# The mixer's scan: windows of 512 tokens, feeds by GpSimd, states turned to tokens and scaled by ScalarE

**Profile.** How to read it: one execution, slowest core, us unless ns; L and a number is a source line. 1 busy time by engine, 2 the same in 40 slices (tenths; PEclk the granted TensorE clock), 3 DMA queues, 4 the chain that set the end, 5 groups by cost and what they waited for, 6 DMA issues and landing times. The chain is left out here.

```text
span 3509.4 us, 54191 instructions
## 1 busy us (share of the span) xinstructions
PE 3219.2 (92%) x19963; PEld 1867.9 (53%) x19965; DVE 2442.7 (70%) x3724; ACT 1778.0 (51%) x3121; POOL 2757.4 (79%) x1205
## 2 busy tenths in 40 slices
PE   5786577749999999999999999999999999998998
PEld 2233223326555555555555555555555555554898
DVE  5898689876776676667666666666666766664564
ACT  3432243225555555555665566555555555555454
POOL 1785067509999999999999999999999999997333
PEclk9888789869999999999999999999999999999999
DMA  1331133120000000000000000000000000000000
GB/s 26 126 108 54 28 120 114 54 59 25 1 4 4 1 4 1 4 1 4 4 1 4 1 10 7 4 4 1 4 1 4 1 4 2 1 1 19 22 23 12
DMA packets 61424, 76.45 MB, mean 22 GB/s; under 512 B 7274, under 2 KB 48820, under 8 KB 61108
## 3 DMA queue, kind: packets, MB, share of 16 engines
q1 hardware_dynamic: 59362, 72.71, 6.5%
q10 hardware_dynamic: 1810, 0.37, 0.1%
HBM read 66.24 MB, written 6.82 MB: 21 GB/s over the span
## 5 line engine op out<-in xcount | busy, mean ns | idle before, releaser
L1555 POOL TENSOR_TENSOR den_g<-den_g,p 128x1024 f32<-128x1024 f32 x888 | 2117.1, 2384 | 143.1 <-ACT p L1477 28.5
L1630 DVE TENSOR_REDUCE quarters<-psum 128x1 f32<-128x512 f32 x2004 | 1291.4, 686 | 649.1 <-PE psum L1006 605.3
L1477 ACT ACTIVATE p<-psum 128x512 f32<-128x512 f32 x2048 | 1084.7, 600 | 385.7 <-PE psum L1354 344.2
L1367 PE MATMUL psum<-p,v 128*64 128x512 f32 x4096 | 922.8, 592 | 0.0
L1367 PEld LDWEIGHTS psum<-p,v 128*64 128x64 f32 x4096 | 293.3, 137 | 581.9 <-issue 506.9
L1006 PE MATMUL psum<-k_main,q_main 64*128 64x512 f32 x2048 | 449.6, 424 | 6.9 <-DVE quarters L1013 5.6
L1354 PE MATMUL psum<-row_shift,row_ones 64*128 64x512 f32 x2048 | 416.8, 390 | 0.0
L1354 PE MATMUL psum<-q_main,k_main 64*128 64x512 f32 x2048 | 413.8, 392 | 2.7 <-PEq L1146 2.7
L1354 PE MATMUL psum<-q_main,k_rest 64*128 64x512 f32 x2048 | 415.7, 390 | 0.0
L1354 PE MATMUL psum<-q_rest,k_main 64*128 64x512 f32 x2048 | 415.4, 390 | 0.0
L737 POOL TENSOR_TENSOR seen<-state,c_sb 128x2048 f32<-128x2048 f32 x64 | 285.4, 4460 | 71.9 <-DVE state L684 62.9
(11 more groups left out here) (285 smaller groups left out, 3349.5 us busy)
## 6 DMA issues: line engine op xcount, KB each, us to landing
c_sb<-bc_rows SPq DMA_DIRECT2D x64, 512.0 KB, 3.5
work<-bc_rows SPq DMA_DIRECT2D x32, 512.0 KB, 4.8
resid<-in_resid SPq DMA_DIRECT2D x8, 256.0 KB, 3.6
x_mid<-resid SPq DMA_DIRECT2D x8, 256.0 KB, 2.6
residual<-x_mid SPq DMA_DIRECT2D x8, 256.0 KB, 5.0
x<-x_mid SPq DMA_DIRECT2D x8, 256.0 KB, 2.7
out<-mixed SPq DMA_DIRECT2D x8, 256.0 KB, 2.3
xa<-x_mid SPq DMA_DIRECT2D x4, 256.0 KB, 3.5
```

What stands on the lines that cost most here:

```text
L1367: last = nc.tensor.matmul(o_bank[hi(h), :], vv[:, kt, hi(h)], p[:, u % LIVE, h, :], start=(kt == 0), stop=(kt == KT - 1))
L1477: nc.scalar.activation(p[:, u % LIVE, h, :], bank_of["score", u, h], ACT.Exp, scale=float(DH) ** -0.5).then_inc(p_ready, 1)
L1555: nc.gpsimd.tensor_tensor(sums, first, src, ALU.add).then_inc(added_g, 1)
L1630: nc.vector.reduce_max(quarters[:, to % 2, h, n:n + 1], bank_of["max", u, h], X_AXIS).then_inc(max_read, 1)
```

**Old kernel.**

- median of 3 runs: 3508.34 us (3506.7 to 3512.48)
- the profiled execution: 3511.21 us, span 3509.4 us
- scan stage of the first sequence: 97.8 to 326.3 us
- busy over the span: PE 92%, DVE 70%, ACT 51%, POOL 79%
- granted clock of TensorE, mean: 0.962

**Computes.**

```python
delta = jax.nn.softplus(x @ Wd1.T @ Wd2_w.T + Wd2_b)
Bm = x @ WB.T
Cm = x @ WC.T
def step(h, inp):
    x_l, d_l, B_l, C_l = inp
    A_bar = jnp.exp(d_l[:, :, None] * A)
    h = A_bar * h + (d_l * x_l)[:, :, None] * B_l[:, None, :]
    y_l = jnp.einsum('ben,bn->be', h, C_l)
    return (h, y_l)
...
y = y + x * W_D
y = y * jax.nn.silu(skip)
```

**Change tried.** The scan goes through 64 items, 4 windows of 512 tokens by 16 states. GpSimd makes the feeds of both halves in one instruction, from a row of B that a DMA spreads, and copies the last state of each window into `carry`. ScalarE writes the decays to PSUM (two pairs of banks), and VectorE scans from there. TensorE turns each block of 128 channels by 128 tokens, so that tokens lie on partitions; ScalarE takes the turned states out of PSUM with C as its per-partition scale, and TensorE adds the products in PSUM with the identity. Once per window VectorE drains the sum to SBUF, TensorE turns it back, and VectorE multiplies it by the gate. `pick`, the split of B and C in `bc`, and the loads of C are gone; the rows of B and C stay in `rows`, and C is turned to tokens once per sequence.

```diff
-        pick = ph.sbuf("pick", [64, 2 * N, P], F32R)
...
-            for c in range(CHUNKS):
-                cols = cols_of(c, BANK)
-                dve.wait_ge(bcd_psum, c + 1)
-                st.link(nc.vector.tensor_copy(bc[:, cols], banks(psum, c, parts=64)))
-                nc.vector.tensor_tensor(bc[32:64, cols], psum[32:64, c * BANK:(c + 1) * BANK],
-                                        bc[32:64, cols].bitcast(F32), ALU.subtract).then_inc(bc_done, 1)
...
+    items = [(w, n) for w in range(WINDOWS) for n in range(N)]
+    FED, STATES, SCALED, ROWS = 3, 3, 3, 4
+    decay_bank = lambda i, h: banks(psum, 2 * (i % 2) + h)
+    turn_bank = lambda j: banks(psum, 4 + j)
+    sum_bank = lambda j: banks(psum, 6 + j)
+    half = lambda bank, k: bank[:, k * E:(k + 1) * E]
+    cols_of = lambda w: slice(w * WINDOW, (w + 1) * WINDOW)
+
+    DRAINED_BEHIND, TURNED_BACK_BEHIND, GATED_BEHIND = 2, 3, 4
+    last_of = lambda w: N * (w + 1) - 1
+        b_sb = work[:].rearrange("p t d -> p (t d)").rearrange("p (s k) -> p s k", s=ROWS)
+        fed = su.sbuf("fed", [P, FED, EH, WINDOW])
+        state = su.sbuf("state", [P, STATES, EH, WINDOW])
+        scaled = su.sbuf("scaled", [P, SCALED, BLOCKS, E])
+        y = su.sbuf("y", [P, BLOCKS, E])
+        c_of = su.sbuf("c_of", [P, TILES, 2 * N])
+        zeros = su.sbuf("zeros", [P, BANK], BF16)
+        (cleared, c_turned, c_copied, a_ready, fed_ready, scanned, carried, turned, taken, summed, drained, turned_back,
+         gated) = (su.sem(s) for s in (
+            "cleared c_turned c_copied a_ready fed_ready scanned carried turned taken summed drained turned_back gated").split())
+        b_loaded = [su.sem(f"b_loaded{k}") for k in range(ROWS)]
+        carries = N * (WINDOWS - 1)
+                for i, (w, n) in enumerate(items):
+                    if i >= ROWS:
+                        sp.wait_ge(fed_ready, i - ROWS + 1)
+                    sp.dma_start(b_sb[:, i % ROWS, :],
+                                 bc_rows[n, cols_of(w)].unsqueeze(0).to_broadcast([P, WINDOW])).then_inc(b_loaded[i % ROWS], 16)
+
+            @block.gpsimd
+            def _(pool):
+                nc.gpsimd.memset(zeros[:], 0.0).then_inc(cleared, 1)
+
+                def keep_last(i):
+
+                    if 0 <= i < carries:
+                        n = items[i][1]
+                        pool.wait_ge(scanned, EH * (i + 1))
+                        nc.gpsimd.tensor_copy(carry[:, n, :].unsqueeze(2), state[:, i % STATES, :, WINDOW - 1:WINDOW]).then_inc(carried, 1)
+
+                for i, (w, n) in enumerate(items):
+                    pool.wait_ge(b_loaded[i % ROWS], 16 * (i // ROWS + 1))
+                    if i >= FED:
+                        pool.wait_ge(scanned, EH * (i - FED + 1))
+                    nc.gpsimd.tensor_tensor(fed[:, i % FED], dx[:, :, cols_of(w)],
+                                            b_sb[:, i % ROWS, :].unsqueeze(1).to_broadcast([P, EH, WINDOW]), ALU.mult).then_inc(fed_ready, 1)
+                    keep_last(i - 2)
+                for i in range(len(items) - 2, len(items)):
+                    keep_last(i)
+
+            @block.scalar
+            def _(act):
+                def decays(i):
+                    if i >= len(items):
+                        return
+                    w, n = items[i]
+                    for h in range(EH):
+                        if i >= 2:
+                            act.wait_ge(scanned, EH * (i - 2) + h + 1)
+                        nc.scalar.activation(decay_bank(i, h), delta[:, h, cols_of(w)], ACT.Exp,
+                                             scale=decay[:, h, n:n + 1]).then_inc(a_ready, 1)
+
+                decays(0)
+                decays(1)
+                act.wait_ge(c_turned, 1)
+                nc.scalar.copy(c_of[:].rearrange("p t k -> p (t k)"), sum_bank(1)).then_inc(c_copied, 1)
+                act.wait_ge(c_copied, 1)
+                for i, (w, n) in enumerate(items):
+                    decays(i + 2)
+                    if i >= SCALED:
+                        act.wait_ge(summed, i - SCALED + 1)
+                    for j in range(2):
+                        act.wait_ge(turned, 2 * i + j + 1)
+                        for k in range(2):
+                            block_ = 2 * j + k
+                            last = nc.scalar.activation(scaled[:, i % SCALED, block_, :], half(turn_bank(j), k), ACT.Copy,
+                                                        scale=c_of[:, w * BLOCKS + block_, N + n:N + n + 1])
+                        last.then_inc(taken, 1)
+
+            @block.vector
+            def _(dve):
+                def drain(w):
+                    dve.wait_ge(summed, last_of(w) + 1)
+                    if w:
+                        dve.wait_ge(turned_back, EH * w)
+                    for j in range(2):
+                        nc.vector.tensor_copy(y[:, 2 * j:2 * j + 2, :].rearrange("p b e -> p (b e)"), sum_bank(j)).then_inc(drained, 1)
+
+                def pass_gate(w):
+                    for h in range(EH):
+                        dve.wait_ge(turned_back, EH * w + h + 1)
+                        nc.vector.tensor_tensor(dx[:, h, cols_of(w)], turn_bank(h), gate[:, h, cols_of(w)], ALU.mult).then_inc(gated, 1)
+
+                for i, (w, n) in enumerate(items):
+                    for h in range(EH):
+                        dve.wait_ge(a_ready, EH * i + h + 1)
+                        dve.wait_ge(fed_ready, i + 1)
+                        if i >= STATES:
+                            dve.wait_ge(turned, 2 * (i - STATES + 1))
+                            dve.wait_ge(carried, min(i - STATES + 1, carries))
+                        nc.vector.tensor_tensor_scan(state[:, i % STATES, h, :], decay_bank(i, h), fed[:, i % FED, h, :],
+                                                     carry[:, n, h:h + 1] if w else 0.0, ALU.mult, ALU.add).then_inc(scanned, 1)
+                    for v in range(WINDOWS - 1):
+                        if i == last_of(v) + DRAINED_BEHIND:
+                            drain(v)
+                        if i == last_of(v) + GATED_BEHIND:
+                            pass_gate(v)
+                drain(WINDOWS - 1)
+                pass_gate(WINDOWS - 1)
+                dve.wait_ge(gated, EH * WINDOWS)
+                for t in range(TILES):
+                    last = nc.tensor.transpose(sum_bank(1)[:, t * 2 * N:(t + 1) * 2 * N], rows[:, t * P:(t + 1) * P], ident[0:2 * N, 0:2 * N])
+                last.then_inc(c_turned, 1)
+
+                def turn(i):
+                    pe.wait_ge(scanned, EH * (i + 1))
+                    for j in range(2):
+                        if i:
+                            pe.wait_ge(taken, 2 * (i - 1) + j + 1)
+                        for v in range(WINDOWS - 1):
+                            if i == last_of(v) + TURNED_BACK_BEHIND + 1:
+                                pe.wait_ge(gated, EH * v + j + 1)
+                        for k in range(2):
+                            at = (2 * j + k) * P
+                            for h in range(EH):
+                                last = nc.tensor.transpose(half(turn_bank(j), k)[:, h * P:(h + 1) * P], state[:, i % STATES, h, at:at + P], ident[:])
+                        last.then_inc(turned, 1)
+
+                def begin_sums(w):
+
+                    if w:
+                        pe.wait_ge(drained, 2 * w)
+                    else:
+                        pe.wait_ge(c_copied, 1)
+                        pe.wait_ge(cleared, 1)
+                    for j in range(2):
+                        nc.tensor.matmul(sum_bank(j), zeros[:, 0:P], zeros[:], start=True, stop=False)
+                        for k in range(2):
+                            at = w * WINDOW + (2 * j + k) * P
+                            for h in range(EH):
+                                nc.tensor.matmul(half(sum_bank(j), k)[:, h * P:(h + 1) * P], xcT[:, h, at:at + P], w_d_diag[:, h, :],
+                                                 start=False, stop=False)
+
+                def add(i):
+                    w, n = items[i]
+                        begin_sums(w)
+                    for j in range(2):
+                        pe.wait_ge(taken, 2 * i + j + 1)
+                        for k in range(2):
+                            last = nc.tensor.matmul(half(sum_bank(j), k), ident[:], scaled[:, i % SCALED, 2 * j + k, :],
+                                                    start=False, stop=(n == N - 1 and k == 1))
+                    last.then_inc(summed, 1)
+
+                def turn_back(w, i):
+                    pe.wait_ge(drained, 2 * (w + 1))
+                        pe.wait_ge(taken, 2 * i + h + 1)
+                        for k in range(BLOCKS):
+                            last = nc.tensor.transpose(turn_bank(h)[:, k * P:(k + 1) * P], y[:, k, h * P:(h + 1) * P], ident[:])
+                        last.then_inc(turned_back, 1)
+
+                for i in range(len(items)):
```

(126 more changed lines are left out.)

**Predicted.** VectorE bounded the scan stage before; TensorE and ScalarE would bound it after, at about 3.2 us per item. From 3508 us, 15 us for two scan stages and 5 us before the scans gave 3488 us, range 3435 to 3550.

**After the run.** Faster: a run takes 1.6% less time than it did.

| | before | after |
|---|---|---|
| median | 3510.41 us (3506.7 to 3512.66, 4 runs) | 3453.2 us (3448.83 to 3454.17, 4 runs) |
| ratio | | 0.9836, 95% interval 0.9819 to 0.9853 |
| span of the profiled execution | 3509.4 us | 3452.3 us |
| up to the first scan stage | 97.8 us | 93.7 us |
| first scan stage | 97.8 to 326.3, 228.5 us | 93.7 to 293.4, 199.7 us |

The kernel became 57 us faster, 1.6%. The two scan stages gave 28.8 and 27.1 us of it; all the rest together gave 1.2 us (4.1 before the first stage, less 2.3 between the stages and 0.6 behind them).

The account below looks back on a forecast made before the run.

Parts of the forecast that it names:

- VectorE sets the pace before: Scan stage before: VectorE's scans and feeds, 12.9 us per two states of 1024 tokens, 16 times, make 206 us.
- the feeds leave its path: Scan stage after: every feed leaves VectorE, leaving it 2.4 us of scans per item; GpSimd needs some 2.6 us.
- TensorE and ScalarE take over nearly together: Scan stage after: these two engines get more work and set the new pace nearly together, about 3.2 us per item.
- the ends of the stage: Scan stage after: about 10 us before TensorE begins, and about 6 us for the last drain, turn and gate.
- TensorE's extra work per window: Scan stage after: zeroing, skip term and way back add 3.8 us per window of 16 items, 0.24 us per item.
- the new pace is about 3.2 us: Scan stage after: time per item; 64 items make 205 us, the stage 221 us, 7.5 us shorter, twice.
- the saving outside the scans: Before the scans: dropping the split of B and C and the selection matrix saves some 5 us.
- ScalarE's term: Scan stage after: four scalings at about 0.42 us and two exponentials at 0.66 us cost 3.0 us per item.
- TensorE's term: Scan stage after: eight transposes at 0.14 us and eight half-width records cost 2.9 us, plus 0.24 us, per item.
- The other side that was named: Scan stage after: PSUM bank waits or 0.89 clock make items 3.6 us, stage 246, kernel 3540 us; slower given 0.30.

**Why the direction was right and the gain nearly three times what was forecast.**

**The main cause.** The feeds left VectorE, the engine that set the pace. Before, two states of 1024 tokens cost it four scans and three feeds, 12.9 us, or 3.2 us for each state and 512 tokens, and it was busy 208 of 228.5 us. With the feeds on GpSimd what is left to VectorE takes 2.35 us, and an item (one state and 512 tokens) is held by TensorE at 2.60 us. The two scan stages became 28.8 and 27.1 us shorter and make up 56 of the 57 us. With the feeds alone put back on VectorE the kernel took 3541.1 us, 88 us more than the 3453.2 us of the change, with an item of 3.49 us and VectorE busy 231 of the stage's 242.8 us. There VectorE made all 64 feeds of a stage, where before it had made 48; without the 16 more an estimate is 3505 us (16 times 1.14 us, what a feed adds to an item, in two stages). Against the 3510.4 us of before, the windows of 512 tokens, the turned states and the scaling by ScalarE would so gain some 5 us by themselves and the feeds the rest; no run with 48 feeds shows it. What those parts do is make room on GpSimd, by a sum of its rows: the products with C, in the view of the kernel before over 100 to 320 us,

```profile
L737 POOL TENSOR_TENSOR seen<-state,c_sb 128x2048 f32<-128x2048 f32 x31 | 140.4, 4529 | 36.9 <-DVE state L684 32.4 <-issue 4.5
```

and the 151.1 us that all the feeds take on GpSimd in the kernel after would together be longer than either stage.

**What was right.** That VectorE sets the pace before, that the feeds leave its path, that TensorE and ScalarE take over nearly together, and the ends of the stage: forecast were 10 us before TensorE's first transposes of states and 6 us behind the last item, measured 8.9 (93.7 to 102.6) and 6.3 us. TensorE's extra work per window was put at 3.8 us, 15 us in four windows; measured are 3.65 us before the third item (104.86 to 111.11 us, less 2.60) and 4.65 at each of three borders, 17.6 us with the waits in it.

**The step that failed: "the new pace is about 3.2 us".** This is the time of an item, forecast to be set by TensorE and ScalarE nearly together. Its terms were 3.0 us for ScalarE and 2.9 us plus 0.24 us of window work for TensorE, 3.14, rounded up. Measured are 2.68 us for ScalarE, and 2.60 us plus 0.28 us (17.6 us by 64 items) for TensorE: the engines were the right ones, and the sizes of their terms were wrong. The 64 items with borders took 184.5 us, 2.88 each, where 205 were forecast. The 20 us between them, twice, are the miss of 37 us (57 less the 20 forecast), and more: the saving outside the scans, put at 5 us, came to 1.2 us in sum.

ScalarE's term was a sum of durations: 0.42 us for 256 elements four times and 0.66 us for 512 twice. But one instruction starts before the last one's record ends. Two exponentials begin 0.615 us apart and scalings 0.355 us, 2.65 us per item (2.68 by their ends). The kernel before showed it already: two exponentials of 1024 elements were joined in 2.19 us, while one has a duration of 1.14. Its timeline:

```profile
199.55 2.19 ACT L650 ACTIVATE a_bar<-delta,decay 128x1024 f32<-128x1024 f32 x2
```

The Trainium skill states the overlap, "ScalarE: Activation LUTs", What ACT_TABLE_LOAD costs: "Back-to-back ACTIVATEs overlap by ≈ 93 ns". By its figures (186 ns, 0.833 ns an element, 93 ns for a scale read from a tile, less the overlap) an estimate is 0.40 us for a scaling, 0.61 for an exponential and 2.8 us per item; the trace agrees for the exponential and is shorter for the scaling, 0.355 us, and the measurement decides.

TensorE's term was 0.30 us too high, of which the transposes are 0.25: put at 0.14 us each, they take 0.109 (eight in 0.87 us). The row that the 0.14 was read from, four transposes joined in 0.66 us, holds the whole record of the last one, 0.27 us, and the three distances between its starts are 0.16, 0.11 and 0.11 us; so the longer first one went into the price of a stream. An addition record was put at 0.223 us, half of 7.13 us by 16, with the last one's 0.59 us in it (without it, 6.54 us by 15, the half is 0.218), and takes 0.216 (eight in 1.73 us).

**The other side that was named** (TensorE and ScalarE wait for each other over two PSUM banks, 3.6 us per item, or the clock stays at 0.89) did not come: in the middle of a window TensorE runs without a gap at a granted clock of 1.00, that is 2.4 GHz. In the stage before it had idled some fifth of the time.

**What holds it now.** With two scalings of 512 elements in place of four of 256 the kernel took 3453.9 us, no change; with half of TensorE's additions left out 3430.1 us, by shorter borders, while the steady item rose to ScalarE's 2.68 us; with both 3406.4 us, at VectorE's 2.35 us, and GpSimd, whose feeds stand 2.45 us apart, kept up with that only by a lead. The 2.68 us are the distance of the ends of ScalarE's records, in the changed kernel too, where their starts say 2.65; there TensorE, late behind each border, goes at its own 2.60 us until it has come up to ScalarE. Open is how much of the 4.65 us of a border a different order would save; none was tried.

**What to carry to other kernels.**

Cost an engine's share of a new pipeline by the distance between the starts of neighbouring instructions in a busy stretch, not by adding up the durations of records: here the durations made 3.0 and 2.9 us of items of 2.68 and 2.60. Where the records grow from one to the next, take the distance between their ends. When a change moves work off the engine that sets the pace, reckon the new item for each engine and look for ties; with TensorE at 2.60 and ScalarE at 2.68 us, relieving either one alone did not bring the steady pace below 2.60, and relieving both let it fall to 2.35. And an engine with slack in the steady pace may still set the borders, where its extra work stands alone.

**What was not expected of the hardware.**

With the feeds on VectorE, GpSimd's copy of 2 elements per partition took 1.10 us (median of 96) where it takes 0.186 us in the changed kernel: it began 0.15 us after VectorE's multiplication of two operands in SBUF (204.42 after 204.27 us) and ended with it. So did 88 of the 96 copies. The other eight, four with VectorE idle and four beside its drain out of PSUM, took 0.19 us. Beside VectorE's scan, whose decays lie in PSUM, GpSimd's feed was hardly lengthened: 2.36 us in the mean and 2.41 at most, against 2.34 us for the first one (97.73 us in the kernel after), when VectorE was idle. The Trainium skill, "Perfetto Trace Analysis", Optimizing Scalar/DVE Operations, says that GpSimd and VectorE share a read port of SBUF, so that moving work between the two may not help; the copy's 1.10 us agrees with the shared port, and the feeds are a case where the move did help: beside a scan with one operand in PSUM they took no longer than by themselves but for some hundredths of a microsecond.

Between the two scan stages, where the changed kernel and the one with half of the additions run the same instructions, the time was 128.1 and 122.8 us; a difference of 5 us there says nothing of a change in the scan. The granted clock differed, 0.71 against 0.76 in the mean: the output projection's 64 matmul records right behind the first scan were busy 10.0 us in the changed kernel, the first 25 of them 0.21 us apart at a granted clock of 1.2 GHz and the others 0.11 us apart at 2.4, and 7.4 us in the other kernel, all at 2.4 GHz; and those that make B, C and the input of delta were busy 8.8 and 7.1 us. These two groups are 4.3 of the 5.3 us.
